# Filler work on the tensor engine ahead of the last stage: zero products in place of real ones

### What is the reference?

```python
x = x + tanh(g_xattn[0]) * L0_xattn(layernorm(x), ctx)      # 16 heads over 77 context tokens
x = x + tanh(g_ffn[0])   * L0_ffn(layernorm(x))             # 6 local attention layers, each with a gated MLP
x = x + tanh(g_xattn[1]) * L1_xattn(layernorm(x), ctx, ctx) # 16 heads of 8
x = x + tanh(g_ffn[1])   * L1_ffn(layernorm(x))             # 8 experts, best two weighted

def L1_ffn(x, gate, experts_w1, experts_w2, experts_w3):
    router_logits = einsum('bsh,he->bse', x, gate)
    routing_weights, selected = top_k(router_logits, 2)
    routing_weights = softmax(routing_weights)
    tok_w = einsum('bsk,bske->bse', routing_weights, onehot(selected))
    g = einsum('bsh,ehi->ebsi', x, experts_w1)
    u = einsum('bsh,ehi->ebsi', x, experts_w3)
    eo = einsum('ebsi,eih->ebsh', silu(g) * u, experts_w2)
    return einsum('ebsh,bse->bsh', eo, tok_w)
```

### What was edited?

The two real filler products before the turning of the normed tokens (512 and 256 columns, float32, four records in the profile) are left out. Nine products of the zeroed tile take their place. Two more of them come right after the turning, ahead of the wait for the turned tokens.

```diff
 WARM = {"start": 9, "keys": 8, "queries": 5, "values": 2, "drain": 2, "residual": 2, "norm": 3, "gelu": 2, "second_norm": 11,
-        "second_queries": 1}
-BUSY = {"first_norm": (512, 512), "first_layer": (256,), "expert_norm": (512, 256)}
+        "second_queries": 1, "expert_norm": 9, "expert_tokens": 2}
+BUSY = {"first_norm": (512, 512), "first_layer": (256,)}
...
             attention(LAST)
-            keep_busy("expert_norm")
+            keep_warm("expert_norm")
             transpose_tokens(LAST + 1, normed, ln_out, LN_E + 1)
+            keep_warm("expert_tokens")
             pe.wait_ge(xt_sb, xt_done(LAST + 1))
             experts()
```

### What does the profiler show before the change?

One profiled execution on the slowest core, in us unless ns is written; L12 is line 12 of the kernel. 1 busy time (PEld: TensorE's weight loads), 2 busy tenths in 40 slices (PEclk: granted clock), 3 DMA queues, 4 the chain that ended last, 5 costly groups with the idle time before them and its releaser, 6 DMA issues.

```text
span 246.8 us, 5172 instructions; the slowest of 8 cores (243.1 to 246.8 us)
## 1 busy us (share of the span) xinstructions
PE 233.7 (95%) x1453; PEld 177.5 (72%) x1453; DVE 149.9 (61%) x513; ACT 160.8 (65%) x545; POOL 95.0 (39%) x117
## 2 busy tenths in 40 slices
PE   8999999999999899998999899998999987989996
PEld 3578556977579565986569575895669755869995
DVE  2045479745995379854997359954797553445332
ACT  2187269956998569964999559975799565631110
POOL 4044069500994049700893029900595010000000
PEclk9999999999999999999999999999999999998888
DMA  6999999999243000700016000420000000000000
GB/s 118 231 275 308 298 355 336 333 331 313 103 139 139 0 3 0 235 23 3 3 35 220 3 0 3 142 115 0 3 4 0 3 0 0 5 0 0 3 0 11
DMA packets 5998, 25.23 MB, mean 102 GB/s; under 512 B 828, under 2 KB 2172, under 8 KB 5330
## 3 DMA queue, kind: packets, MB, share of 16 engines
q1 hardware_dynamic: 5458, 24.29, 31.0%
q10 hardware_dynamic: 512, 0.61, 1.2%
HBM read 24.83 MB, written 0.07 MB: 101 GB/s over the span
## 4 chain that ended last, share of the span: by engine, by line
PE 39%; issue 36%; POOL 12%; DVE 11%; ACT 0%; POOLq 0%; DVEq 0%
PE ps L709 7%; POOL rnorm L937 6%; PE ps L568 5%; PE ps L462 4%; POOL rot_cos L930 4%; PE ps L719 3%; PE ps L537 3%; PE ps L608 3%; PE ps L513 3%; DVE rot_sin L1036 2%; DVE turned L1060 2%; PE ps L585 2%; POOL rstd L922 2%; PE ps L642 2%; DVE row_min L1071 1%
## 5 line engine op out<-in xcount | busy, mean ns | idle before, releaser
L937 POOL TENSOR_TENSOR rnorm<-sumsq,minus_half 128x4 f32<-128x4 f32 x48 | 51.2, 1068 | 33.5 <-DVE sumsq L1043 33.0
L832 ACT ACTIVATE probs<-ps,row_min 128x128 f32<-128x128 f32 (+1 forms) x128 | 37.8, 363 | 1.5 <-DVE row_min L1071 1.3
L1071 DVE TENSOR_REDUCE row_min<-ps 128x2 f32<-128x256 f32 (+1 forms) x64 | 25.1, 393 | 16.7 <-PE ps L568 14.2
L922 POOL TENSOR_TENSOR rstd<-moments,minus_half 128x1 f32<-128x1 f32 x10 | 5.6, 556 | 76.7 <-DVE moments L1113 48.9
L568 PE MATMUL ps<-keys_t,queries_t 128*128 128x256 f32 x96 | 31.0, 405 | 0.0
L930 POOL TENSOR_TENSOR rot_cos<-rot_cos,rot_sin 128x256 f32<-128x256 f32 x42 | 30.4, 729 | 0.0
L462 PE MATMUL ps<-warm 128*128 128x512 bf16 x90 | 27.2, 416 | 1.2 <-DVE warm L1207 1.2
L513 PE MATMUL ps<-wqkv,x_shift_t 128*128 128x256 f32 x96 | 26.7, 380 | 0.2 <-DVE half_gate L1010 0.2
L822 ACT ACTIVATE keys_t<-ps 64x128 f32<-64x128 f32 x96 | 25.8, 269 | 0.6
L608 PE MATMUL ps<-values,probs_t 128*128 128x65 f32 x192 | 25.7, 267 | 0.0
L608 PEld LDWEIGHTS ps<-values,probs_t 128*128 128x128 f32 x192 | 25.2, 191 | 0.6
(11 more groups left out here) (149 smaller groups left out, 424.6 us busy)
## 6 DMA issues: line engine op xcount, KB each, us to landing
wqkv<-in_wqkv SPq DMA_DIRECT2D x5, 1536.0 KB, 28.6
wqkv<-in_experts SPq DMA_DIRECT2D x8, 768.0 KB, 6.9
wo_w<-in_wo_w SPq DMA_DIRECT2D x6, 853.0 KB, 16.8
wqkv<-in_wqkv SPq DMA_DIRECT2D x2, 512.0 KB, 13.3
w_full<-in_w_full SPq DMA_DIRECT2D x6, 128.0 KB, 26.3
row<-in_row SPq DMA_DIRECT2D x1, 578.0 KB, 11.9
wkv_a<-in_wkv_a SPq DMA_DIRECT2D x2, 256.0 KB, 5.2
wqo_a<-in_wqo_a ACTq DMA_DIRECT2D x2, 256.0 KB, 9.0
```

Of the source, the lines that this page charges most:

```text
L832: act.activation(probs[:, n % 2, h, 0:keys], found, ACT.Exp, bias=row_min[:, n % 2, h:h + 1], scale=-1.0).then_inc(p_sb, 1)
L937: pool.tensor_tensor(rnorm[:, m % 2], sumsq[:, m % 2], minus_half[:], ALU.pow).then_inc(rn_sb, 1)
L1071: dve.tensor_reduce(row_min[:, n % 2], found, AX.X, ALU.min).then_inc(mn_sb, 1)
```

### How fast was the old version?

| what | value |
|---|---|
| time, median of 3 runs | 248.47 us (246.0 to 248.68) |
| the profiled execution: its own time / span of its slowest core | 248.58 us / 246.8 us (core 4) |
| spans of cores 0 to 7 | 246.5, 246.2, 243.8, 243.1, 246.8, 246.0, 246.1, 246.5 us |
| mean granted clock of cores 0 to 7 | 0.982, 0.983, 0.993, 1.000, 0.983, 0.983, 0.983, 0.983 |
| TensorE products, busy | 233.7 us, 95% |
| TensorE weight loads, busy | 177.5 us, 72% |
| ScalarE / VectorE / GpSimd, busy | 160.8 / 149.9 / 95.0 us |
| products of the zeroed tile (line 462) | 90, 27.2 us busy |

### What was predicted before the run?

Where the change acts, the layer norm's chain, not TensorE, was taken to set the end. The chain sum was 0, at most 0.1 us more, and a later clock fall might give 0.3 us: no change, 248.2 us, range 245.6 to 249.4.

### Faster or slower?

Faster: a run takes 0.89% less time than it did.

| | before | after |
|---|---|---|
| time, median of 20 runs each | 248.75 us | 246.02 us |
| ratio, 95% interval | | 0.9911 (0.9888 to 0.9933) |
| the profiled execution: time / slowest span | 248.58 / 246.8 us | 245.6 / 243.8 us |
| cores of the profiled execution at 0.81 through the experts | 6 of 8 | 0 of 8 |

The kernel is 0.9% faster. All ratios and, where nothing else is said, all counts in this document are of executions in which neither die (cores 0 to 3, cores 4 to 7) ran clearly behind the other.

What follows compares the result with a forecast made beforehand.

Steps and rivals of the forecast that it cites:

- the likeliest case: Whole kernel: no change, 248.2 us; within 1% had a chance of 0.70.
- the side case of the prediction: Experts: lighter filler keeps the clock at 1.00 in all cores, up to 3.6 us back, 244.9 us; faster by over 1%: 0.20.
- The chain of waits: Around the turning, before the router: filler ends in time in TensorE's idle 0.72 and 0.37 us; sum 0, at most 0.1 us more.
- The clock in the experts: Later experts: fall to 0.81 follows 4.5 us of dense real products, left unchanged; less work ahead may delay it, 0.3 us.
- The way to a slower kernel: Gap and first expert: zero products too little activity, clock 1.2 GHz, plus 3 us, 251.5 us; slower by over 1%: 0.10.

### Why was the prediction right in the time and wrong in the reason?

The prediction said 248.2 us, no change, range 245.6 to 249.4. Measured were 246.02 us and a ratio of 0.9911 (0.9888 to 0.9933). The time lies within the range and within 1%, but it is a gain clear of noise, and the likeliest case missed it by 2.2 us. What came is the side case of the prediction, the clock at 1.00 on all cores, put at 244.9 us; it stood under "faster by over 1%" with a chance of 0.20. That the number still lies in the range is luck, not the forecast mechanism.

**The chain of waits: right.** The first step said that the filler ends in time, on both sides of the turning, and that the sum on the chain is zero. From the turning of the normed tokens to the router it took 0.70 us before and after, on core 4 in either trace. Nine zero products took 2.11 us and two 0.59 us where 1.9 and 0.43 us had been put, and the nine still ended at 218.35 us, just ahead of the turning at 218.41.

**The clock in the experts: the step that failed.** The prediction took the fall to 0.81 as brought by some 4.5 us of dense real products in the experts, which the change does not touch, and allowed only a delay of 0.3 us. In the trace after, all eight cores run the experts at 1.00, where six of eight had 0.81 before. One expert follows the other after 2.68 us in place of 3.20, and core 4 is 3.2 us shorter. The dense stage is the same in both, so density alone does not bring the fall. Nor was it the lighter work that kept the clock up, as the side case had it: real numbers in the new filler (0 of 28 pairs) and more float32 work than before (0 of 36) kept it up as well.

**Why it falls, or does not: the main cause.** What counts is that the filler lasts, so that TensorE has less waiting just ahead of the dense stage. Before, the filler ended early, and TensorE waited 0.72 us for the normed tokens and 0.37 us for the turned ones; in 47 executions of that kernel 27 of 188 pairs of neighbouring cores fell to 0.81 in the experts. After, both waits are filled, and 1 of 72 pairs fell. Four kernels hold this against the other readings. Zeros in the same short float32 products: 9 of 32 pairs fell, ratio 0.9997. Real numbers in the nine and two bfloat16 products: 0 of 28, ratio 0.9944 (0.9906 to 0.9981). Bfloat16 filler cut to the old 1.46 us: falls again, 2 of 32, ratio 0.9996. Real float32 filler drawn out to 2.10 us ahead and 0.60 us behind: 0 of 36. In sum 38 of 252 pairs fell with short filler and 1 of 136 with long, whatever its kind or values; these sums join executions on different chips. The weak leg is the short bfloat16 kernel: its 2 of 32 alone would not part it from the long ones. Four further executions of it, in which one die had a core behind at 249 us or more, have 3 fallen pairs of 8 on the other die; that makes 5 of 40, where the long bfloat16 kernels counted in the same way have 2 of 106.

**Why the time follows.** The metric is the slowest of 8 cores, and one fallen pair is enough. Executions of the kernel before with a fallen pair took 248.40 us in the median and those without one 246.20 us; about half (23 of 47) had one. The kernel after took 246.02 us: it is the kernel before without the fall, and no faster than that. So the gain hangs on how often the kernel before falls. Among its 20 executions of the result 14 took 247.8 to 249.1 us, where with this kernel only executions with a fallen pair were seen, and the ratio is 0.9911; where only 6 of 16 had one, the long float32 filler came to 0.9978.

**The size, had the reason been right.** The side case of the prediction, clock at 1.00 everywhere, was put at 244.9 us, 3.6 us less. In the profiled execution the slowest span fell by 3.0 us. Two things make the difference: the saved time per core is 3.2 us and not the 3.9 us worked out from 20.6 us at 0.81, as not all of an expert's time follows the clock (0.52 us of 3.20 is 16%, not 19%). The span difference of 246.8 - 243.1 = 3.7 us seemed to bear the 3.9 us out, but core 4 also came to the router 0.5 us later than core 3 (219.09 against 218.58 us). And a core with another dip, 3.4 us at 0.50 in the last cross attention, sets the end in many executions (core 0 after: 0.992, 243.8 us).

**The way to a slower kernel: did not happen.** It was that zero products might not keep the clock from 1.2 GHz, with 3 us lost in the 3.8 us of the first expert. They do keep it: the clock was 1.00 on all cores from the filler on. With no filler at all, after 2.02 us without work, all eight traced cores ran at 0.50 in the first experts, with a loss of the size that was put: the upward products took 5.45 us on core 0 and 6.71 us on core 3 in place of 3.82. (The 3.82 us are those of the first two experts, which the prediction took for one.) That kernel took 1.0026 (0.9978 to 1.0073) of the time before, as no pair fell to 0.81 in it.

**What the Trainium skill says to it.** The page "TensorE: Matmul & The Clock Gate", Part 1: The HAM clock gate, describes a third state beside the two levels, a peak-current limiter at 13/16 of the clock, set off by dense matmuls on three cores of a die. The level, 0.8125, agrees with the 0.81 in the rows. Its reach does not: the page has the whole die slowed, and here, with zeros in the short float32 filler, cores 0 and 1 stood at 0.983 and 0.982 over their spans while cores 2 and 3 of the same die had 1.000; the measurement decides, and in this kernel it strikes neighbours in pairs. That the 0.81 comes from this limiter is read from the level alone. The page adds that all-zero operands do not trip it. For the filler ahead of the stage no run here shows such an effect; the experts' own operands were real in every run, so the sentence itself was not tried.

**What stays open.** Why occupied time ahead of a dense stage keeps the clock up is not shown. A step of load after a wait would fit, but no run varied the step itself. With only the wait of 0.37 us closed 0 of 32 pairs fell; with only that of 0.72 us closed 0 of 20, but in a further execution, in which die 0 ran behind, cores 0 and 1 had fallen (0.983 and 0.976). Whether one wait matters more than the other, and whether closing both does more than closing one, was not resolved.

### What carries over to other kernels?

Let filler on TensorE ahead of a dense stage last until that stage begins, as long as it delays nothing: here filler of 1.46 us kept the clock from 1.2 GHz but not from 0.81, and 2.11 and 0.59 us in the same gaps kept it from both in all but 1 of 72 pairs, at no cost on the chain. Read the granted clock of all cores over all executions before a stage's clock is taken as given; it was a matter of chance in which the work just ahead of the stage set the odds. And since the slowest of 8 cores is the time, a fall of one pair in seven cost half of the executions 2.2 us.

### What did the runs show of the hardware?

The granted clock had a level of 0.81 between 1.00 (2.4 GHz) and 0.50 (1.2 GHz), entered 4.5 to 5.1 us into the dense stage (core 4 before: experts from 219.33, clock 1.00 to 223.8; core 6: from 218.71 to 223.7) and held until the end. Here are two stretches of core 4 before:

```profile
223.20:223.80 0.60, 0.60 (x8) 0.60 (x7) 0.57 (x2) 0.00 (x0) 0.00 (x0) 1.00 0.00 0
223.80:227.00 3.20, 3.20 (x27) 3.20 (x26) 1.23 (x3) 0.60 (x1) 0.00 (x0) 0.82 0.00 0
```

By the clocks over the spans it struck both cores of a pair or neither, in all executions counted. A clock of 0.81 cost 3.2 us over the experts, 0.52 of the 3.20 us of each expert.
